# Self-attention slots: rounding of q and k behind the first exponential, copy of the first half behind the second

## The chip, the cores and the metric

One core of one Trainium2 chip runs the whole program. The metric is device time of one execution in microseconds (us). Its engines are TensorE (PE; its weight loads are shown as PEld), VectorE (DVE), ScalarE (ACT), GpSimd (POOL) and SyncE (SP), each of which runs its own list of instructions in the order of the program and waits on semaphores for the others.

## What is computed

Four transformer layers on x (8 batches of 256 tokens, 256 channels), each self-attention, cross-attention to a context of 77 tokens and a feed-forward part, and behind them one more cross-attention. Self-attention is what the change touches:

```python
for i in range(DEPTH):                        # 4 layers
    h = _ln(x, ln1_g[i], ln1_b[i])
    qkv = h @ w_qkv[i]
    q, k, v = jnp.split(qkv, 3, axis=-1)
    sa = _mha(_heads(q), _heads(k), _heads(v)) @ w_sa_o[i] + b_sa_o[i]
    x = sa + x
    ...                                       # cross-attention, feed-forward

def _mha(q, k, v):                            # 16 heads of 64
    attn = jax.nn.softmax(jnp.einsum('bhqd,bhkd->bhqk', q, k) * SCALE, axis=-1)
    out = jnp.einsum('bhqk,bhkd->bhqd', attn, v)
```

## The kernel before

All matmuls are done in a rounded format (fp32r). To keep accuracy a number is split into a rounded part ("hi") and the remainder ("lo"), and a product is three matmuls: hi with hi, hi with lo, lo with hi. The hi part is a copy with rounding (ScalarE or GpSimd), the lo part a subtraction (VectorE or GpSimd). That makes many small operations between matmuls, and each engine's order of them is written out by hand.

Self-attention goes batch by batch, and in a batch by 8 slots, numbered s = 0 to 7, one for each pair of heads. `batches` (L1301) calls a slot function for each engine: batch 0 in mode "first", batches 1 to 6 in a hardware loop ("steady"), batch 7 in mode "last", and one more slot 0 in mode "tail", which finishes the last pair while cross-attention begins. In slot s the kernel works at several pairs at once: scores, maxima and exponentials of pair s, projection of q and k for pair s + 1, transposes, rounding and the product with v for pair s - 1, and the output projection for pair s - 2. In slots 0, 1, 2, 3, 5 and 7 there is also a value projection (twice as long in 3 and 5). The layer norm of the next batch is spread over the slots: statistics in 1, normalization in 3, transposes and scaling in 4, splitting in 6.

What each engine does in a slot, in its order:

- TensorE, `a_slot_pe`: the transposes `turn(0)` of pair s - 1 (in slots 5 and 7 they were done at the end of the slot before), the scores of both heads (L572, into PSUM tiles `sc[0]` and `sc[1]`), in slot 4 the layer norm's transposes (`ln_turn`), the projection of q and k into `pj` (L264 to L266), `turn(1)` (L555), the product with v of head 0 `out_of(1, 0)` (L545, into `pv[0]`), the output projection into `po`, the value projection into `pv[1]`, in slots 4 and 6 the early transposes, and `out_of(1, 1)` (L545, into `pt[1]`). The scores wait for the second exponential of the slot before (`a_ex`, it frees `sc[1]`) and for the remainders of q and k (`pj_free`). `out_of(1, j)` waits for `lo(j)` (`a_pl`). The projection waits for the layer norm's remainder (`ln_hT`).
- ScalarE, `a_slot_act`: `hi(0)` (L638, rounds transposed probabilities), `exp(0)` (L652, two halves, each with a read of the accumulated sum), in slot 4 the layer norm's scaling `ln_raw_act` (L362), `hi(1)`, `halves_meet(1, 0)` (L643, copies half of the product of head 0 to the other partitions), `a_qk_act` (L479 and L480, rounded q and k from `pj` into `qkh`), `exp(1)`, the rounding of v (L514), `halves_meet(1, 1)`.
- VectorE, `a_slot_dve`: `top(0)` (L711, row maxima of the scores), `lo(0)` (L720), in slot 2 the residual addition (L784), `top(1)`, `inverse(0)` (L716, inverse of the sums), in slot 1 `ln_stats`, in slot 3 `ln_apply` (L337), `lo(1)`, `add(1, 0)` (L730), `a_qk_dve` (L484 and L486, remainders of q and k into `qkl`), in slot 6 `ln_lo` (L371, layer norm's remainder), `inverse(1)`, the remainder of v (L519), `add(1, 1)` (L730). `add(1, j)` waits for `halves_meet(1, j)`, and `inverse(j)` for `exp(j)`.
- GpSimd, `a_slot_pool`: `over_sum(0)` (L809, divides the probabilities, waits for `inverse(0)`), pieces of weights to be split (L406, L409), in slot 6 the rounding of the layer norm (L829), `over_sum(1)` (waits for `inverse(1)`), and the splitting of the output (L793, L798), which waits for `add(1, 1)`.

Of the kernel before, what the change touches and what calls it, by code (L numbers as in the profile page):

```python
# [99 lines left out]
def build(nc, x, ctx_t, mask, wts, par, rows, rows_f, out):  # L100
    with ExitStack() as ctx:
# [179 lines left out]
        def following(b, mode):  # L281

            return 0 if mode == "last" else b + 1
# [74 lines left out]
        def ln_raw_act(act, st, use):  # L358
            act.wait_ge(v_full, use)
            gb = pk[:, (st - 1) * 4:st * 4] if st else pn[:, :]  # L360
            for c in range(2):
                act.activation(htr[:, c, :], vb[:, c * S:(c + 1) * S], ACT.Identity, bias=gb[:, 2 + c:3 + c],  # L362
                               scale=gb[:, c:c + 1]).then_inc((v_hi, v_free)[c], 1)
# [87 lines left out]
        def low_hi(act, l, i):  # L451
            src, (hi, lo) = low_half(i)
            if i % 2 == 0:
                act.wait_ge(stg_in, (l * PER_LAYER + NA_HIGH + i // 2 - 2) * 16)
            act.activation(hi, src, ACT.Copy).then_inc(w_hi, 1)
# [171 lines left out]
        def a_slot_act(act, a, s, mode, b0=None):  # L627
            new, old = mode != "tail", (lambda k: s - k >= 0 or mode != "first")
            at = lambda k: old(k) and (new or s - k < 0)
            N = lambda k, j: a.heads + (s - k) * 2 + j + 1  # L630

            def hi(j):
                act.wait_ge(a_tp, N(1, j))
                if old(2):
                    act.wait_ge(a_pv, N(2, j))
                elif a.l:
                    act.wait_ge(c_f2, a.past)
                act.activation(pth[:, j, :], pt[j][:, :], ACT.Copy).then_inc(a_ph, 1)  # L638

            def halves_meet(k, j):  # L640
                act.wait_ge(a_pv, N(k, j))
                src, dst = (slice(D, P), slice(0, D)) if j == 0 else (slice(0, D), slice(D, P))
                act.activation(part[dst, :], head_bank(j)[src, :], ACT.Copy).then_inc(a_pc, 1)  # L643

            def exp(j):
                act.wait_ge(a_mx, N(0, j))
                if old(1):
                    act.wait_ge(a_tp, N(1, j))
                elif a.l:
                    act.wait_ge(c_gw, a.past)  # L650
                for q in range(2):
                    last = act.activation(prob[:, j, q * S:(q + 1) * S], sc[j][:, q * S:(q + 1) * S], ACT.Exp,  # L652
                                          bias=nmax[:, j, q:q + 1], accum_out=psums[:, j, q:q + 1])
                last.then_inc(a_ex, 1)

            if at(1):
                hi(0)
            if new:
                exp(0)
            if b0:  # L660
                b_exp_act(act, b0, 0, "first")
            if mode == "first" and s == 2:
                act.wait_ge(par_in, a.l * 32 + 32)
                act.wait_ge(pn_in, a.l * 16 + 16)
            if new and s == A_LN:
                ln_raw_act(act, 1 if mode == "last" else 0, a.vuses + A_LN_USE)
            if at(1):
                hi(1)
                halves_meet(1, 0)
            if mode == "first":  # L670
                for i in LOW_HI[a.l > 0].get(s, ()):
                    low_hi(act, a.l, i)
            if mode == "last" and s == 7:
                act.wait_ge(a_sc, a.heads + 2 * s)
                b_qk_act(act, 0, a.uses + NPAIR, 1)
            elif new:
                if old(1):
                    act.wait_ge(a_sc, a.heads + 2 * s)
                a_qk_act(act, (s + 1) % NPAIR, a.uses + s + 1)
            if b0:  # L680
                act.wait_ge(a_sc, a.heads)
                b_qk_act(act, 1, b0.uses + 1, 2)
            if new:
                exp(1)
            if new and s in A_V and not (s == 7 and mode == "last"):
                if old(2):
                    act.wait_ge(a_pv, N(2, 1))
                a_v_act(act, A_V[s], a.vuses + A_VNTH[s])
            if mode == "last" and s >= 6:
                act.wait_ge(a_pv, N(2, 1))  # L690
            if mode == "last" and s == 6:
                k_part_act(act, 0, a.vuses + A_VNTH[7], 0, KN)
            if mode == "last" and s == 7:
                k_part_act(act, 0, a.vuses + A_VNTH[7] + 1)
            if b0:
                act.wait_ge(a_pv, a.heads - 4)
                b_v_act(act, 0, b0.vuses + B_USE_OF["v", 0, 0])
            if at(1):
                halves_meet(1, 1)
            if mode == "first":  # L700
                for i in LOW_HI_END[a.l > 0].get(s, ()):
                    low_hi(act, a.l, i)

        def a_slot_dve(dve, a, s, mode, b, b0=None):
            new, old = mode != "tail", (lambda k: s - k >= 0 or mode != "first")
            at = lambda k: old(k) and (new or s - k < 0)
            N = lambda k, j: a.heads + (s - k) * 2 + j + 1

            def top(j):
                dve.wait_ge(a_sc, N(0, j))  # L710
                dve.tensor_reduce(nmax[:, j, 0:2], sc[j][:, :].rearrange("p (q k) -> p q k", q=2), AX.X, ALU.max,  # L711
                                  negate=True).then_inc(a_mx, 1)

            def inverse(j):
                dve.wait_ge(a_ex, N(0, j))
                dve.reciprocal(rsum[:, j, 0:2], psums[:, j, 0:2]).then_inc(a_rc, 1)  # L716

            def lo(j):
                dve.wait_ge(a_ph, N(1, j))
                dve.tensor_tensor(ptl[:, j, :], pt[j][:, :], f(pth[:, j, :]), ALU.subtract).then_inc(a_pl, 1)  # L720

            def add(k, j):
                p = (s - k) % NPAIR
                dve.wait_ge(a_pc, N(k, j))
                if j == 0 and old(k + 2):
                    dve.wait_ge(a_ol, a.pairs + (s - k) - 1)
                elif j == 0 and a.l:
                    dve.wait_ge(b_ol, a.past)
                r = slice(D * j, D * j + D)
                dve.tensor_tensor(otr[r, p % 2, :], head_bank(j)[r, :], part[r, :], ALU.add).then_inc(a_ot, 1)  # L730

            if new and s == 0 and mode == "first":
                a_v_dve(dve, A_V[7], a.vuses)
            if new:
                top(0)
            if b0:
                b_top_dve(dve, b0, 0)
            if at(1):
                lo(0)
            if b0:  # L740
                b_inverse_dve(dve, b0, 0)
            if s == 2 and mode != "first":
                residual(dve, a_op, a.pairs, a_xr, b - 1, a.biases)
            if new:
                top(1)
            if s == 0 and mode == "first" and a.l:
                residual(dve, c_f2, a.past, c_xr, B - 1, a.l * 24, pv[0])
            if new:
                inverse(0)
            if mode == "first" and s == 1 and a.l == 0:  # L750
                dve.wait_ge(x_next, 16)
            if mode == "first" and s == 7 and a.l == 0:
                dve.wait_ge(x_rest, 16)
            if new and s == 1:
                ln_stats(dve, following(b, mode), a.lns + 1)
            if new and s == 3:
                ln_apply(dve, following(b, mode), a.lns + 1)
            if at(1):
                lo(1)
                add(1, 0)  # L760
            if mode == "last" and s == 7:
                b_qk_dve(dve, 0, a.uses + NPAIR, 1)
            elif new:
                a_qk_dve(dve, (s + 1) % NPAIR, a.uses + s + 1)
            if b0:
                b_qk_dve(dve, 1, b0.uses + 1, 2)
            if new and s == 6:
                ln_lo(dve, a.lns + 1)
            if new:
                inverse(1)  # L770
            if new and s in A_V and not (s == 7 and mode == "last"):
                a_v_dve(dve, A_V[s], a.vuses + A_VNTH[s])
            if mode == "last" and s == 6:
                k_part_dve(dve, 0, a.vuses + A_VNTH[7], 0, KN)
            if mode == "last" and s == 7:
                k_part_dve(dve, 0, a.vuses + A_VNTH[7] + 1)
            if at(1):
                add(1, 1)
# [1245 lines left out]
```

## Time and profile before

| what | value |
|---|---|
| median of 3 runs | 3141.09 us (3140.87 to 3142.43) |
| the profiled execution, in all | 3141.5 us |
| its span (first to last instruction) | 3139.7 us |
| mean granted clock of TensorE | 0.998 |
| self-attention | 4 layers x 8 batches x 8 slots = 256 slots |

Busy time in the profile is that in which an engine had an instruction under way. TensorE's matmuls are pipelined, so it can be shown busy and yet not work at its peak; an instruction shown with "idle before" and a releaser is one that had to wait. In the timelines times are us from the span's start; an operation may start shortly before the end of the one ahead of it on its engine.

### The profile page before, as it was taken

The page shows a single profiled execution, that of the slowest core. Times are in us where ns is not written, and L with a number is a line of the kernel's source. Part 1 is how long each engine was busy: PE and PEld are TensorE (multiplying, and loading weights), DVE is VectorE, ACT ScalarE, POOL GpSimd, SP SyncE. Part 2 cuts the span into 40 slices and gives each one's busy share as a digit, 9 for nine tenths or more (in the row PEclk, how much of TensorE's full clock was granted, in tenths as well). Part 3 has the DMA queues.
Part 4 walks back from the last instruction along what each step waited for, and adds up shares of the span by engine and source line. Part 5 has one row for each costly group of instructions (what it writes and reads, how often), then busy time and mean ns, then how long its engine had stood idle before and what let it go on. Part 6 is the DMA issues. An engine that isn't in the chain of part 4 may idle for free.

```text
span 3139.7 us, 80389 instructions
## 1 busy us (share of the span) xinstructions
PE 3035.2 (97%) x25636; PEld 2890.8 (92%) x25636; DVE 2428.3 (77%) x5850; ACT 2473.2 (79%) x8153; POOL 2201.8 (70%) x2692
## 2 busy tenths in 40 slices
PE   7999999999999999999999999999999999999998
PEld 6999999998899999999899999999899999999877
DVE  6888888845888888864788888873788888883577
ACT  6888888867888888876788878886788888996655
POOL 6777767777777767777777766777777776778311
PEclk9999999999999999999999999999999999999999
DMA  3000011101000001100100001110100001111200
GB/s 101 21 7 13 7 31 32 32 24 40 21 13 7 14 20 37 32 23 33 35 7 13 13 13 31 39 23 28 40 14 10 10 14 30 32 35 42 69 14 14
DMA packets 94390, 81.15 MB, mean 26 GB/s; under 512 B 76720, under 2 KB 80816, under 8 KB 94128
## 3 DMA queue, kind: packets, MB, share of 16 engines
q1 hardware_dynamic: 92400, 76.23, 8.8%
q8 instruction: 141, 2.31, 0.3%
q10 hardware_dynamic: 1728, 1.61, 0.2%
q14 instruction: 121, 0.99, 0.1%
HBM read 55.26 MB, written 2.10 MB: 18 GB/s over the span
## 4 chain that ended last, share of the span: by engine, by line
PE 71%; ACT 11%; issue 7%; DVE 6%; POOL 4%; DMA 1%; ACTq 0%; POOLq 0%; SPq 0%; DVEq 0%
PE sc L572 7%; PE pj L264 6%; PE pt L555 5%; PE pj L265 5%; PE pj L266 5%; PE pv L264 3%; PE pv L266 3%; PE pv L265 3%; PE pt L963 3%; PE po L264 3%; PE po L265 3%; PE po L266 3%; PE sc L266 3%; PE sc L264 3%; PE sc L265 3%
## 5 line engine op out<-in xcount | busy, mean ns | idle before, releaser
L809 POOL TENSOR_TENSOR prob<-prob,rsum 128x512 f32<-128x512 f32 x512 | 535.4, 1046 | 373.3 <-DVE rsum L716 371.8
L652 ACT ACTIVATE prob<-sc,nmax 128x256 f32<-128x256 f32 x1024 | 478.0, 477 | 189.6 <-DVE nmax L711 189.4
L720 DVE TENSOR_TENSOR ptl<-pt,pth 128x512 fp32r<-128x512 f32 x512 | 352.8, 689 | 135.3 <-ACT pth L638 127.2
L798 POOL TENSOR_TENSOR otl<-otr,oth 128x256 fp32r<-128x256 f32 x512 | 378.2, 739 | 40.2
L793 POOL TENSOR_TENSOR oth<-otr,ones 128x256 fp32r<-128x256 f32 x512 | 342.0, 668 | 52.1 <-DVE otr L730 44.4
L711 DVE TENSOR_REDUCE nmax<-sc 128x2 f32<-128x512 f32 x512 | 351.1, 686 | 22.2 <-PE sc L572 13.8
L638 ACT ACTIVATE pth<-pt 128x512 fp32r<-128x512 f32 x512 | 306.8, 599 | 74.1 <-PE pt L555 67.8
L1047 ACT ACTIVATE prob<-sc,nmax 128x77 f32<-128x77 f32 x1024 | 319.1, 324 | 18.1 <-DVE nmax L1098 10.6
L264 PE MATMUL pj<-hTh,w0h 128*128 128x256 f32 x1024 | 316.0, 309 | 6.1 <-DVE hTl L371 3.2
L555 PE MATMUL pt<-ident,prob 128*128 128x128 f32 x2048 | 309.8, 274 | 7.1 <-POOL prob L809 6.0
L1158 POOL TENSOR_TENSOR prob<-prob,rsum 128x308 f32<-128x308 f32 x256 | 179.1, 700 | 195.1 <-DVE rsum L1093 194.6
L266 PE MATMUL pj<-hTh,w0l 128*128 128x256 f32 x1024 | 290.9, 284 | 0.0
L265 PE MATMUL pj<-hTl,w0h 128*128 128x256 f32 x1024 | 290.6, 284 | 0.0
L1076 ACT ACTIVATE part<-pv 64x256 f32<-64x256 f32 x512 | 194.2, 379 | 81.0 <-PE pv L1000 70.9
L555 PEld LDWEIGHTS pt<-ident,prob 128*128 128x128 f32 x2048 | 235.3, 141 | 15.2 <-POOL prob L809 14.9
L1278 POOL TENSOR_TENSOR ptl<-prob,pth 128x256 fp32r<-128x256 f32 x256 | 188.4, 737 | 85.9 <-ACT pth L1247 82.7
L1134 DVE TENSOR_TENSOR otr<-pv,part 64x256 f32<-64x256 f32 x512 | 215.0, 420 | 20.0 <-ACT part L1076 6.5
L264 PEld LDWEIGHTS pj<-hTh,w0h 128*128 128x128 f32 x1024 | 195.5, 191 | 36.4 <-issue 4.3
L652 ACT ACTIVATION_READ_ACCUMULATOR prob<-sc,nmax 128x1 f32 x1024 | 211.4, 206 | 0.0
L1047 ACT ACTIVATION_READ_ACCUMULATOR prob<-sc,nmax 128x1 f32 x1024 | 207.6, 203 | 0.0
L572 PE MATMUL sc<-qkh 64*128 64x256 f32 x1024 | 172.5, 330 | 28.0 <-ACT prob L652 26.3
L265 PEld LDWEIGHTS pj<-hTl,w0h 128*128 128x128 f32 x1024 | 196.3, 192 | 0.0
(306 smaller groups left out, 12351.5 us busy)
## 6 DMA issues: line engine op xcount, KB each, us to landing
staged<-in_wts SPq DMA_DIRECT2D x82, 512.0 KB, 3.6
kbk<-w0h SPq DMA_DIRECT2D x192, 39.0 KB, 2.0
kbk<-w0l SPq DMA_DIRECT2D x192, 39.0 KB, 2.0
landed<-in_wts SPq DMA_DIRECT2D x13, 512.0 KB, 6.5
kbk<-w1h SPq DMA_DIRECT2D x64, 39.0 KB, 2.0
kbk<-w1l SPq DMA_DIRECT2D x64, 39.0 KB, 2.0
out_y<-otr SPq DMA_DIRECT2D x8, 256.0 KB, 2.1
xres<-in_x SPq DMA_DIRECT2D x1, 1536.0 KB, 9.7
```

The lines of the kernel that those rows point to most:

```text
L264: pe.matmul(o, wh, mh, start=start, stop=False, skip_group_check=lint)
L265: pe.matmul(o, wh, ml, start=False, stop=False, skip_group_check=lint)
L266: return pe.matmul(o, wl, mh, start=False, stop=stop, skip_group_check=lint)
L555: last = pe.transpose(pt[j][:, kt * S + q * P:kt * S + (q + 1) * P], prob[:, j, q * S + kt * P:q * S + (kt + 1) * P], ident[:, :])
L572: last = pe.matmul(sc[j][:, q * S:(q + 1) * S], w[r, s % 2, qs], m[r, s % 2, ks], start=n == 0, stop=n == 2)
L652: last = act.activation(prob[:, j, q * S:(q + 1) * S], sc[j][:, q * S:(q + 1) * S], ACT.Exp, bias=nmax[:, j, q:q + 1], accum_out=psums[:, ...
L711: dve.tensor_reduce(nmax[:, j, 0:2], sc[j][:, :].rearrange("p (q k) -> p q k", q=2), AX.X, ALU.max, negate=True).then_inc(a_mx, 1)
L720: dve.tensor_tensor(ptl[:, j, :], pt[j][:, :], f(pth[:, j, :]), ALU.subtract).then_inc(a_pl, 1)
L793: pool.tensor_tensor(oth[:, m, :], otr[:, m, :], ones[:, :].to_broadcast([P, S]), ALU.mult)\
L798: pool.tensor_tensor(otl[:, m, :], otr[:, m, :], f(oth[:, m, :]), ALU.subtract)\
L809: pool.tensor_tensor(v, v, rsum[:, j, 0:2].unsqueeze(2).to_broadcast([P, 2, S]), ALU.mult).then_inc(a_nm, 1)
L1047: last = act.activation(prob[:, m, k * KC:(k + 1) * KC], sc[m][:, q * 2 * KP + j * KP:q * 2 * KP + j * KP + KC], ACT.Exp, bias=nmax[:, m, ...
```

## The change

The two files differ in the order of calls in `a_slot_act` and `a_slot_dve`; TensorE's and GpSimd's lists are the same. On ScalarE `a_qk_act` now stands directly behind `exp(0)`, then come `hi(1)`, the splitting of weights in layer-first batches (`low_hi`), `exp(1)`, `halves_meet(1, 0)`, and in slot 4 the scaling `ln_raw_act`. On VectorE `a_qk_dve` stands behind `inverse(0)`, then come `lo(1)`, the layer norm's statistics (slot 1) or normalization (slot 3), `inverse(1)`, in slot 6 `ln_lo`, and `add(1, 0)`.

```diff
--- before.py
+++ after.py
@@ -662,14 +662,6 @@
             if mode == "first" and s == 2:
                 act.wait_ge(par_in, a.l * 32 + 32)
                 act.wait_ge(pn_in, a.l * 16 + 16)
-            if new and s == A_LN:
-                ln_raw_act(act, 1 if mode == "last" else 0, a.vuses + A_LN_USE)
-            if at(1):
-                hi(1)
-                halves_meet(1, 0)
-            if mode == "first":
-                for i in LOW_HI[a.l > 0].get(s, ()):
-                    low_hi(act, a.l, i)
             if mode == "last" and s == 7:
                 act.wait_ge(a_sc, a.heads + 2 * s)
                 b_qk_act(act, 0, a.uses + NPAIR, 1)
@@ -680,8 +672,17 @@
             if b0:
                 act.wait_ge(a_sc, a.heads)
                 b_qk_act(act, 1, b0.uses + 1, 2)
+            if at(1):
+                hi(1)
+            if mode == "first":
+                for i in LOW_HI[a.l > 0].get(s, ()):
+                    low_hi(act, a.l, i)
             if new:
                 exp(1)
+            if at(1):
+                halves_meet(1, 0)
+            if new and s == A_LN:
+                ln_raw_act(act, 1 if mode == "last" else 0, a.vuses + A_LN_USE)
             if new and s in A_V and not (s == 7 and mode == "last"):
                 if old(2):
                     act.wait_ge(a_pv, N(2, 1))
@@ -751,23 +752,24 @@
                 dve.wait_ge(x_next, 16)
             if mode == "first" and s == 7 and a.l == 0:
                 dve.wait_ge(x_rest, 16)
-            if new and s == 1:
-                ln_stats(dve, following(b, mode), a.lns + 1)
-            if new and s == 3:
-                ln_apply(dve, following(b, mode), a.lns + 1)
-            if at(1):
-                lo(1)
-                add(1, 0)
             if mode == "last" and s == 7:
                 b_qk_dve(dve, 0, a.uses + NPAIR, 1)
             elif new:
                 a_qk_dve(dve, (s + 1) % NPAIR, a.uses + s + 1)
             if b0:
                 b_qk_dve(dve, 1, b0.uses + 1, 2)
+            if at(1):
+                lo(1)
+            if new and s == 1:
+                ln_stats(dve, following(b, mode), a.lns + 1)
+            if new and s == 3:
+                ln_apply(dve, following(b, mode), a.lns + 1)
+            if new:
+                inverse(1)
             if new and s == 6:
                 ln_lo(dve, a.lns + 1)
-            if new:
-                inverse(1)
+            if at(1):
+                add(1, 0)
             if new and s in A_V and not (s == 7 and mode == "last"):
                 a_v_dve(dve, A_V[s], a.vuses + A_VNTH[s])
             if mode == "last" and s == 6:
```

## Rows read from the trace of the kernel before

**Rows 1.** The page, busy time, share of the span and instructions of each engine.

```profile
PE 3035.2 (97%) x25636; PEld 2890.8 (92%) x25636; DVE 2428.3 (77%) x5850; ACT 2473.2 (79%) x8153; POOL 2201.8 (70%) x2692
```

**Rows 2.** By stretch, a batch without slot 3: from:to, length, busy per engine.

```profile
220.52:226.43 5.91, 5.88 (x55) 5.51 (x54) 4.75 (x12) 4.73 (x16) 3.43 (x4) 1.00 0.00 0
226.43:232.35 5.92, 5.92 (x52) 5.57 (x52) 5.63 (x17) 5.01 (x16) 5.60 (x6) 1.00 0.00 0
232.35:238.16 5.81, 5.81 (x53) 5.51 (x53) 5.37 (x12) 4.70 (x16) 4.31 (x7) 1.00 0.00 0
...
244.69:250.91 6.22, 5.68 (x53) 5.23 (x52) 4.79 (x11) 5.20 (x17) 4.43 (x5) 1.00 0.00 0
250.91:257.43 6.52, 6.52 (x59) 6.22 (x60) 4.73 (x12) 5.30 (x16) 5.21 (x6) 1.00 0.27 80
257.43:263.16 5.73, 5.37 (x48) 4.83 (x47) 4.94 (x11) 4.38 (x15) 3.86 (x5) 1.00 0.00 0
263.16:268.98 5.82, 5.82 (x52) 5.52 (x53) 4.86 (x12) 4.66 (x15) 3.38 (x4) 1.00 0.00 0
```

**Rows 3.** Table of waits: engine, line, releaser: us in total, times, longest.

```profile
PEld sc L572 <- ACT prob L652: 39.6, 98, 0.7
...
PEld sc L572 <- DVE qkl L486: 13.3, 34, 0.8
```

**Rows 4.** Timeline, ScalarE in slot 6: start, us, engine, line, operation, [idle before <-releaser].

```profile
259.17 0.48 ACT L652 ACTIVATE prob<-sc,nmax 128x256 f32<-128x256 f32 x1 [0.92 <-DVE nmax L711]
...
261.54 0.38 ACT L479 ACTIVATE qkh<-pj 128x256 fp32r<-128x256 f32 x1
...
262.08 0.48 ACT L652 ACTIVATE prob<-sc,nmax 128x256 f32<-128x256 f32 x1
...
262.89 0.22 ACT L652 ACTIVATION_READ_ACCUMULATOR prob<-sc,nmax 128x1 f32 x1
```

**Rows 5.** Timeline, VectorE in slot 6.

```profile
258.44 0.69 DVE L711 TENSOR_REDUCE nmax<-sc 128x2 f32<-128x512 f32 x1
259.16 0.69 DVE L720 TENSOR_TENSOR ptl<-pt,pth 128x512 fp32r<-128x512 f32 x1
259.77 0.68 DVE L711 TENSOR_REDUCE nmax<-sc 128x2 f32<-128x512 f32 x1
...
262.23 0.42 DVE L484 SCALAR_TENSOR_TENSOR qkl<-pj,qkh 128x256 fp32r<-128x256 f32 x1
...
262.90 0.68 DVE L371 TENSOR_TENSOR hTl<-norm,hTh 128x512 fp32r<-128x512 f32 x1
```

**Rows 6.** Timeline, GpSimd in slot 6.

```profile
261.60 1.04 POOL L829 TENSOR_TENSOR hTh<-norm,ones 128x512 fp32r<-128x512 f32 x1
```

**Rows 7.** Tile norm (min/median/max ns, start); then timelines.

```profile
L337 DVE TENSOR_SCALAR norm<-xres,mv,rstd x2: 397/766/1135, 241.3 to 241.6; 128x256 f32 x2
...
241.42 1.13 POOL L809 TENSOR_TENSOR prob<-prob,rsum 128x512 f32<-128x512 f32 x1 [0.62 <-DVE rsum L716]
...
657.17 0.74 POOL L1278 TENSOR_TENSOR ptl<-prob,pth 128x256 fp32r<-128x256 f32 x1
...
657.70 0.76 DVE L371 TENSOR_TENSOR hTl<-norm,hTh 128x512 fp32r<-128x512 f32 x1 [3.09 <-ACT hTh L367]
```

**Rows 8.** Timelines: VectorE residual in slot 2, ScalarE scaling in slot 4.

```profile
234.70 0.68 DVE L784 TENSOR_TENSOR xres<-po,xres 128x512 f32 x1
...
247.34 1.02 ACT L362 ACTIVATE norm<-pv,pn 128x256 f32<-128x256 f32 x2
```

**Rows 9.** Timeline, TensorE in slots 0 and 1, and end of slot 6's projection.

```profile
223.31 0.36 PE L545 MATMUL pv<-pth,vhl 128*128 128x256 f32 x1
...
225.31 0.28 PE L545 MATMUL pt<-pth,vhl 128*128 128x256 f32 x1
...
231.25 0.39 PE L545 MATMUL pt<-pth,vhl 128*128 128x256 f32 x1
...
259.75 0.28 PE L266 MATMUL pj<-hTh,w0l 128*128 128x256 f32 x1
```

## The prediction

> **What bounds the kernel now.** I read the page first. TensorE is busy for 97% of the span and the other three engines for 70 to 79% [rows 1], so only what makes TensorE wait, or lets it wait less, can move the time. The change touches the self-attention slots alone (256 of them, 4 layers of 8 batches of 8 slots, one pair of heads each). Next I read one steady batch of layer 0, cut at the instants when a slot's scores start on TensorE; the other steady batches repeat these lengths, some 48.4 us for the eight slots. Slots 2 and 7 take 5.81 and 5.82 us with TensorE busy all through. Slots 4 and 6 have holes: 5.68 busy of 6.22, and 5.37 of 5.73 [rows 2]. The table of waits says what ends the holes before the scores: the exponentials of the slot before, on ScalarE, and more rarely the rounding remainder of q and k on VectorE [rows 3]. That is what the change goes at. A look at TensorE's order shows two more places where it takes something from VectorE in mid-slot: the first product of probabilities and values, which starts 2.79 us after the scores (223.31 - 220.52) and needs `lo(0)`, and the second, which starts after 4.79 us (225.31 - 220.52) and needs `lo(1)` [rows 9].
>
> **Rates for the walk.** I count from S, the start of a slot's scores, and take all steps from slot 6, where S is 257.43. `top(0)` starts at S+1.01; `lo(0)` 0.72 behind it, `top(1)` 0.61 behind that, and the next VectorE step 0.60 later [rows 5]. ScalarE's first exponential starts 0.73 behind `top(0)` [rows 4, 5] and frees the engine about 0.92 later; a block of exponentials ends 1.03 after its start (262.08 to 262.89 + 0.22) [rows 4]. The projection of the next q and k ends at 259.75 + 0.28, S+2.60 [rows 9]. The two q/k copies occupy ScalarE for 0.54 (261.54 to 262.08), and VectorE's first remainder starts 0.69 behind their start; the next VectorE operation behind both remainders starts 0.67 later (262.23 to 262.90) [rows 4, 5]. A subtraction lasts 0.69. From VectorE to TensorE I add 0.06.
>
> **Part 1: q/k copies and remainders moved up.** Nothing is added or removed, 2 ScalarE and 2 VectorE operations per slot change place; no DMA moves. ScalarE used to wait after the first exponential for the transposes. The copies fill that hole, so the second exponential ends near S+4.85 where it ended at S+5.68 in slot 6 (263.11). The remainders end near S+4.1, long before the next scores want them. So the waits of [rows 3] go. What is late next is `lo(1)`, for it now stands behind the remainders. In a plain slot the copies start at S+2.65, the remainders at 3.34, `lo(1)` at 4.01, it ends at 4.70 and TensorE has it at 4.76, just under the 4.79 at which it is wanted: slots 0 and 1 become 5.80 (gains 0.11 and 0.12; in slot 1 the layer-norm statistics no longer stand ahead of `lo(1)`). This margin is 0.03.
>
> Slot 2 is not plain: the residual addition sits ahead of `top(1)` [rows 8]; with its 0.68, as long as `top(1)`, its step is about 0.59 too. The chain is 1.09 + 0.72 + 0.61 + 0.59 + 0.60 + 0.08 + 0.67 = 4.36, `lo(1)` ends at 5.05, TensorE has it at 5.11 and not at 4.79. It starts at 1.09 because in slot 1 the statistics now stand ahead of `add(1,0)` and `add(1,1)`. A late start of these products costs another 0.08, as slot 1 shows now: they start at 231.25, S+4.82, only 0.03 late, and the slot is 0.12 longer than its neighbours [rows 2, 9]. Slot 2 loses 0.40.
>
> Slot 4: its projection ends 0.39 later, since the layer norm's transposes stand ahead. Copies at 3.03, `lo(1)` ends at 5.08, products at 5.14. From such a start to the next scores slot 1 needs 1.10, 0.44 of it transposes that slots 4 and 6 have done earlier, so 0.66 to 0.67 here: 5.81, not 6.22, a gain of 0.41. Slot 6: products at 4.76, 5.42, not 5.73, a gain of 0.31. Slot 3 has twice the value projection ahead of the second products, and stays.
>
> **Part 2: `halves_meet(1,0)` and the layer norm's scaling behind the second exponential.** The copy (0.38) is not urgent. The scaling `ln_raw_act` (1.02 for both halves, [rows 8]) used to stand early in slot 4; now `halves_meet(1,1)` is queued behind it, behind that `add(1,1)`, and in VectorE's queue `top(0)` of slot 5. Walk of slot 4: copies 3.03, `hi(1)` 3.58, exponential 4.20 to 5.23, copy to 5.63, scaling to 6.68, `halves_meet(1,1)` to 7.08, `add(1,1)` to 7.54, `top(0)` at 7.57. That is 1.76 in slot 5, where 1.01 was possible. `lo(0)` ends at 1.76 + 0.72 + 0.69 = 3.17, TensorE has it at 3.23, wanted at 2.79. Slot 5 loses 0.46.
>
> **Part 3: the inverse moved ahead of `ln_lo` in slot 6.** Now GpSimd's rounding of the layer norm (L829) runs from S+4.17 to 5.21 [rows 6], `ln_lo` (L371) runs when VectorE reaches it, and only then comes the inverse that lets GpSimd divide. In the new order the inverse is through at about 4.89 + 0.17 = 5.06, so GpSimd's division `over_sum(1)` is ready at 5.13 and starts back to back behind L829, at 5.17, while `ln_lo` gets L829's signal at 5.25. Both read SBUF, `ln_lo` two tensors from it. What the trace shows of such pairs: of the two L337 in a slot 3 one took 397 ns and the other 1135, with GpSimd's division beside it from 241.42 to 242.55; and `ln_lo` itself, started at 657.70 with a GpSimd operation still on to 657.91, took 0.76 instead of 0.68 [rows 7, 5]. So the VectorE operation stands until about 0.13 before the GpSimd one ends. Here that end is 5.17 + 1.04 = 6.21, and `ln_lo` ends at 6.76, not 5.93.
> The Trainium skill (SBUF — State Buffer, Who interferes with whom) says that VectorE and GpSimd share one pair of ports, that a VectorE instruction with two SBUF inputs contends with a GpSimd one that reads SBUF, and of the two-port modes that whoever issues first has the pair for the whole instruction. Taken whole for this pair, `ln_lo` would end at 6.90, and the loss of slot 7 below would be 1.32; the trace's 0.76 bears the shorter wait out.
> Behind `ln_lo` stand `add(1,0)` and `add(1,1)` (0.44, then 0.46 with its gap), so `top(0)` of slot 7 comes at 6.68 + 0.44 + 0.46 = 7.58, which is 2.16 there (slot 6 is 5.42 long). The next projection gets its input at 6.82 - 5.42 = 1.40, not 0.90, but this is hidden by the next: `lo(0)` arrives at 3.63, not 2.79; copies at 2.16 + 0.73 + 0.92 = 3.81, `lo(1)` ends 2.05 later at 5.86, products at 5.91, next scores 1.10 later: 7.00, not 5.82. Slot 7 loses 1.18.
>
> **Sum.** Per steady batch -0.11 - 0.12 + 0.40 - 0.41 + 0.46 - 0.31 + 1.18 = +1.09 us. 28 batches (steady and last ones) give +30.5. The four first batches have waits of their own for weights, which hide the loss of slot 5; I take +0.5 for each, with bounds of 0 and 1.1. The tail slot between self- and cross-attention comes once per layer; its copies only change places, and I put it at nothing. Together +32.5 on the span of 3139.7, 3172.2; the run of that span took 3141.5 in all, and the median is 3141.1, so 3173.6, called 3174.
>
> **Rivals.** (a) `ln_lo` wins: if the second exponential of slot 6 ends more than 0.12 later than walked, VectorE has reached `ln_lo` first and GpSimd waits, which nobody feels. Then `top(0)` of slot 7 is at 1.35, its `lo(1)` ends at 5.03, the slot takes 6.19 and loses 0.37: +0.28 per batch, times 28 is 8, and 1 for the first batches: 3150. Against it: the order of the two signals is 0.08 to 0.12 apart in the walk, for it: that is little. (b) Faster: `top(0)` in slot 5 comes by S+1.32, because ScalarE's tail in slot 4 is shorter than my sum of seven steps; then slot 5 loses nothing, and with `ln_lo` first it is 0.28 - 0.46 = -0.18 per batch, times 32 is -6: 3135. The rows give 1.02 for the scaling and 0.38 for each copy, so 0.44 is hard to find. (c) The margin of 0.03 in slots 0 and 1 is missed, by 0.1 in each: 0.18 with its surcharge, for both +0.3 to 0.4 per batch, 3182 to 3185. For it speaks how small the margin is, against it that `lo(1)` is reached by a chain whose steps repeat to 0.01. (d) The moves cancel within 0.2%, about what a measurement of this kernel can tell from no change: slot 2 and slot 7 lose half of what I say and (a) holds: about 3142. That the program does not do what it says is not open: the queues run in program order.
>
> **Chances.** The forecast with its margins kept 0.45; (c) on top of it 0.18; (a) 0.19; (d) 0.10; (b) 0.08. Faster by over 0.2%: 0.08, within: 0.10, slower: 0.82. The range has to take in (a) and most of (c): 3146 to 3184.
>
> **What would show it.** In a steady batch: no wait of the scores for the exponentials; `lo(1)` ending the idle time of TensorE in slots 2, 4 and 6, `lo(0)` in slots 5 and 7; slot lengths 5.8, 5.8, 6.2, 6.5, 5.8, 7.0, 5.4, 7.0; L371 with a duration near 1.5 us in the 28 to 32 batches of self-attention, and GpSimd's division starting before it. If L371 stays at 0.68, (a) is right. If slot 5 is 6.5 long, part 2 is wrong.

## The result, and the profile after

The changed kernel takes 3172.5 us (median) against 3140.8 before; the ratio is 1.0102 with a 95% interval of 1.009 to 1.0114. It is slower by 32 us; forecast were 3174 us and a range of 3146 to 3184. One of the six executions of the changed kernel took 10112.9 us, for no reason that its record shows, and is left out of the ratio. The profiled execution has a span of 3170.9 us, 31.2 more than before, at nearly the same granted clock of TensorE (0.999, before 0.998).

The first line of the page, which answers to [rows 1]: TensorE is shown busy for 27 us more with the same 25636 matmuls, so its busy share (97% in both) doesn't tell the two kernels apart.

```profile
PE 3062.6 (97%) x25636; PEld 2893.0 (91%) x25636; DVE 2436.7 (77%) x5850; ACT 2439.9 (77%) x8153; POOL 2194.4 (69%) x2692
```

The table by stretch, slots 0 to 7 of a steady batch of layer 0 (from:to, length, then busy time of TensorE, its weight loads, VectorE, ScalarE, GpSimd, as in [rows 2]):

```profile
223.08:228.95 5.87, 5.87 (x54) 5.56 (x53) 4.71 (x12) 4.67 (x16) 3.40 (x5) 1.00 0.00 0
228.95:234.80 5.85, 5.85 (x53) 5.55 (x52) 5.06 (x16) 4.69 (x16) 4.89 (x7) 1.00 0.00 0
234.80:240.91 6.11, 6.07 (x54) 5.56 (x53) 5.71 (x14) 4.73 (x16) 4.56 (x7) 1.00 0.00 0
240.91:247.43 6.52, 6.52 (x59) 6.22 (x58) 5.39 (x13) 4.77 (x16) 4.73 (x6) 1.00 0.00 0
247.43:253.23 5.80, 5.73 (x51) 5.23 (x50) 4.79 (x11) 4.53 (x15) 4.33 (x6) 1.00 0.00 0
253.23:260.07 6.84, 6.79 (x59) 6.25 (x58) 4.73 (x12) 5.84 (x18) 5.04 (x6) 1.00 0.25 77
260.07:265.49 5.42, 5.39 (x48) 4.86 (x47) 4.69 (x11) 4.14 (x14) 3.85 (x6) 1.00 0.00 0
265.49:272.54 7.05, 6.34 (x54) 5.58 (x53) 6.43 (x13) 5.06 (x16) 4.09 (x5) 1.00 0.00 0
sum 49.46, PE 48.56 PEld 44.81 DVE 41.51 ACT 38.44 POOL 34.89; mean PE 6.07 PEld 5.60 DVE 5.19 ACT 4.80 POOL 4.36
```

Against [rows 2], slots 4 and 6 have become shorter (6.22 to 5.80, 5.73 to 5.42), as less stands ahead of the second exponential on ScalarE. Slots 2, 5 and 7 have become longer (5.81 to 6.11, 6.52 to 6.84, 5.82 to 7.05). The batch is 49.46 us long, 1.0 us more than before, and there are 32 batches.

The table of waits. The scores' waits for the exponentials and for the remainders of q and k, both in [rows 3], are gone from its upper part; the costliest waits of TensorE for another engine are now for `lo(1)` and `lo(0)` (L721) and for the layer norm's remainder (L371):

```profile
PEld pt L545 <- DVE ptl L721: 23.4, 72, 0.8
PEld pv L545 <- DVE ptl L721: 21.4, 44, 1.4
PE pj L264 <- DVE hTl L371: 18.3, 36, 4.0
```

The largest loss begins in slot 6, whose scores start at 260.07. VectorE's timeline there (start, duration):

```profile
264.81 0.17 DVE L717 RECIPROCAL rsum<-psums 128x2 f32<-128x2 f32 x1
265.32 1.51 DVE L371 TENSOR_TENSOR hTl<-norm,hTh 128x512 fp32r<-128x512 f32 x1 [0.34 <-POOL hTh L831]
266.75 0.41 DVE L731 TENSOR_TENSOR otr<-pv,part 64x256 f32<-64x256 f32 x1
267.19 0.43 DVE L731 TENSOR_TENSOR otr<-pt,part 64x256 f32<-64x256 f32 x1
267.65 0.69 DVE L712 TENSOR_REDUCE nmax<-sc 128x2 f32<-128x512 f32 x1
```

And GpSimd's:

```profile
264.25 1.04 POOL L831 TENSOR_TENSOR hTh<-norm,ones 128x512 fp32r<-128x512 f32 x1
265.24 1.04 POOL L811 TENSOR_TENSOR prob<-prob,rsum 128x512 f32<-128x512 f32 x1
```

`ln_lo` (L371) took 0.68 us in [rows 5]. It takes 1.51 now, with GpSimd's division (L811) started 0.08 us ahead of it, and it ends 0.55 us after that division. So it is in all 32 batches (1.51 us in each). Everything that stands behind it on VectorE moves: `top(0)` (L712) of slot 7 starts at 267.65, 2.16 us after its scores, where 1.01 is possible.

The second chain, ScalarE in slot 4, whose scores start at 247.43:

```profile
251.01 0.61 ACT L638 ACTIVATE pth<-pt 128x512 fp32r<-128x512 f32 x1
251.49 0.49 ACT L652 ACTIVATE prob<-sc,nmax 128x256 f32<-128x256 f32 x1
...
252.95 1.02 ACT L362 ACTIVATE norm<-pv,pn 128x256 f32<-128x256 f32 x2
254.00 0.38 ACT L643 ACTIVATE part<-pt 64x256 f32<-64x256 f32 x1
```

and behind it VectorE:

```profile
254.40 0.43 DVE L731 TENSOR_TENSOR otr<-pt,part 64x256 f32<-64x256 f32 x1 [1.03 <-ACT part L643]
254.86 0.69 DVE L712 TENSOR_REDUCE nmax<-sc 128x2 f32<-128x512 f32 x1
255.59 0.69 DVE L721 TENSOR_TENSOR ptl<-pt,pth 128x512 fp32r<-128x512 f32 x1
```

The scaling (L362) holds back the second copy (L643), this `add(1,1)` (L731), this `top(0)` (254.86, 1.63 us into slot 5) and this `lo(0)`, which ends at 256.28; TensorE wanted it at 253.23 + 2.79 = 256.02, and starts that product at 256.33, which is nearly the 0.32 by which slot 5 has grown:

```profile
256.33 0.39 PE L545 MATMUL pv<-pth,vhl 128*128 128x256 f32 x1
```

### The profile page after: what moved, and what is told of

It reads as the page before. It is cut to its first block, busy times and chain, and to the rows that moved or that the text cites. A ratio compares the mean times of both kernels' runs of the same rounds, so it can differ in the third digit from the quotient of the medians.

```text
span 3170.9 us, 80390 instructions
## 1 busy us (share of the span) xinstructions
PE 3062.6 (97%) x25636; PEld 2893.0 (91%) x25636; DVE 2436.7 (77%) x5850; ACT 2439.9 (77%) x8153; POOL 2194.4 (69%) x2692
## 4 chain that ended last, share of the span: by engine, by line
PE 65%; issue 10%; ACT 9%; DVE 8%; POOL 7%; DMA 1%; POOLq 0%; DVEq 0%; ACTq 0%; SPq 0%
PE pj L264 5%; PE sc L572 4%; PE pj L265 4%; PE pj L266 4%; PE pt L555 4%; PE pv L264 4%; PE pv L266 3%; PE pv L265 3%; PE pt L965 3%; PE po L264 3%; PE po L265 3%; PE po L266 3%; PE sc L266 3%; PE sc L264 3%; PE sc L265 3%
## 5 line engine op out<-in xcount | busy, mean ns | idle before, releaser
L811 POOL TENSOR_TENSOR prob<-prob,rsum 128x512 f32<-128x512 f32 x512 | 532.6, 1040 | 275.8 <-DVE rsum L717 275.3
L712 DVE TENSOR_REDUCE nmax<-sc 128x2 f32<-128x512 f32 x512 | 350.9, 686 | 51.9 <-PE sc L572 45.3
L721 DVE TENSOR_TENSOR ptl<-pt,pth 128x512 fp32r<-128x512 f32 x512 | 351.1, 686 | 18.8 <-ACT pth L638 11.2
L652 ACT ACTIVATION_READ_ACCUMULATOR prob<-sc,nmax 128x1 f32 x1024 | 219.4, 214 | 0.0
L1049 ACT ACTIVATION_READ_ACCUMULATOR prob<-sc,nmax 128x1 f32 x1024 | 207.7, 203 | 0.0
L266 PEld LDWEIGHTS pj<-hTh,w0l 128*128 128x128 f32 x1024 | 195.4, 191 | 0.0
```

The lines of the kernel that those rows point to most:

```text
L266: return pe.matmul(o, wl, mh, start=False, stop=stop, skip_group_check=lint)
L811: pool.tensor_tensor(v, v, rsum[:, j, 0:2].unsqueeze(2).to_broadcast([P, 2, S]), ALU.mult).then_inc(a_nm, 1)
L1049: last = act.activation(prob[:, m, k * KC:(k + 1) * KC], sc[m][:, q * 2 * KP + j * KP:q * 2 * KP + j * KP + KC], ACT.Exp, bias=nmax[:, m, ...
```

## The experiments

All are edits of the changed kernel, except e7, which is one of the kernel before. The theory: slot 7 is long because `ln_lo` stands behind GpSimd's division at an access to SBUF that the two engines share; slot 5 because of the scaling on ScalarE; slots 0, 1, 2, 4 because `lo(1)` stands behind the remainders of q and k.

### e1: `ln_lo` ahead of the inverse again

```diff
-            if new:
-                inverse(1)
             if new and s == 6:
                 ln_lo(dve, a.lns + 1)
+            if new:
+                inverse(1)
```

> The changed kernel with one pair of calls back in the old order: ln_lo ahead of inverse(1) in slot 6. Port theory (ln_lo stands 0.8 us because GpSimd's division got the shared access to SBUF first): L371 falls from 1.51 to 0.68 us, slot 7 from 7.05 to about 6.26, 32 times 0.79 is 25 us, 3147 us. Rival (ln_lo is slow because of whatever ScalarE and TensorE do at that point of the new schedule): L371 stays near 1.5, slot 7 changes by 0.1 us, 3169 us or more.

Measured: 3149.7 us, ratio 1.003 (1.0018 to 1.0041). Four `ln_lo` of the steady batches of layer 0 (min/median/max in ns):

```profile
L371 DVE TENSOR_TENSOR hTl<-norm,hTh x4: 691/692/693, 212.9 to 359.1; 128x512 fp32r<-128x512 f32 x4
```

In batches 2 to 6 of all layers slot 7 takes 6.25 to 6.35 us (7.00 to 7.09 in the changed kernel), and no other slot moves by more than 0.02; in batch 1 slot 0 becomes 0.14 to 0.18 longer. So 23 of the 32 us hang on the order of these two calls. That alone doesn't say whether the order costs, or the neighbour on GpSimd.

### e2: GpSimd held, on a count that was already reached

```diff
                     pool.tensor_tensor(hTh[:, :, :], htr[:, :, :], ones[:, :].unsqueeze(2).to_broadcast([P, 2, S]),
                                        ALU.mult).then_inc(ln_hh, 1)
+                    pool.wait_ge(ln_hT, a.lns + 1 + GIVEN)
                 over_sum(1)
```

> The changed kernel with VectorE's order left as it is; GpSimd alone waits in slot 6, ahead of over_sum(1), until ln_lo is done. Port theory: L371 0.68 us, the division starts about 0.7 us later and nobody feels it, slot 7 6.2 us, 32 times 0.86 is 27 us, 3145 us. Rival (the order on VectorE costs the time, not what GpSimd does beside it): L371 stays at 1.5, and with the division later still the time is 3172 us or more.

Measured: 3173.1 us, ratio 1.0104 (1.0087 to 1.0121), slot 7 at 7.01 to 7.06 in batches 2 to 6 of layer 0. The count is that of the layer norm of the batch before, so nothing was held: my mistake, and no evidence for the rival. It serves as a repeat of the changed kernel, 0.6 us from its median.

### e5: GpSimd held, on the count of this batch

```diff
+                    pool.wait_ge(ln_hT, a.lns + 2 + GIVEN)
                 over_sum(1)
```

> The run e2_gpsimd_held waited for a count of ln_lo that is already reached a batch earlier, so it changed nothing (3173.1 us, a repeat of the changed kernel). Here the count is one higher, that of this batch's ln_lo. Port theory: L371 0.68 us, GpSimd's division behind it, slot 7 about 6.2 us instead of 7.05, 3145 us. Rival (the order on VectorE costs the time): L371 stays at 1.5 and slot 7 at 7.0 or more, 3172 us or more.

Measured: 3148.0 us, ratio 1.002 (1.0011 to 1.003). VectorE in slot 6:

```profile
261.54 0.69 DVE L371 TENSOR_TENSOR hTl<-norm,hTh 128x512 fp32r<-128x512 f32 x1 [0.35 <-POOL hTh L831]
```

GpSimd, its division now behind that:

```profile
260.46 1.04 POOL L831 TENSOR_TENSOR hTh<-norm,ones 128x512 fp32r<-128x512 f32 x1
262.39 1.04 POOL L811 TENSOR_TENSOR prob<-prob,rsum 128x512 f32<-128x512 f32 x1 [0.89 <-DVE hTl L371]
```

VectorE's order is that of the changed kernel, GpSimd does the same work later, and 25 us are back, with slot 7 at 6.19 to 6.28 in batches 2 to 6. The order on VectorE costs nothing by itself; what GpSimd does beside `ln_lo` does.

### e6: the same neighbour, but one SBUF input

```diff
             if new and s == 6:
-                ln_lo(dve, a.lns + 1)
+                dve.wait_ge(ln_hh, a.lns + 2)
+                dve.tensor_tensor(hTl[:, :, :], pj[:, :].rearrange("p (c s) -> p c s", c=2), f(hTh[:, :, :]),
+                                  ALU.subtract).then_inc(ln_hT, 1)
```

> The changed kernel, all orders left as they are; in slot 6 the subtraction of ln_lo takes its first operand from the PSUM tile pj (free then) instead of from htr in SBUF, so that it has one SBUF input, as L721 has. It leaves out the layer norm's true remainder. Port theory: with GpSimd's division still starting 0.07 us ahead of it, it lasts 0.69 us and not 1.51, slot 7 about 6.2, 3145 us. Rival (any VectorE operation stands at that point, for the division's reads or for the signal it waits on): 1.5 us, 3172 us.

Measured: 3147.6 us, ratio 1.002 (1.0011 to 1.0029). VectorE (the subtraction is L771 here):

```profile
262.70 0.69 DVE L771 TENSOR_TENSOR hTl<-pj,hTh 128x512 fp32r<-128x512 f32 x1 [0.35 <-POOL hTh L833]
```

GpSimd:

```profile
262.63 1.04 POOL L813 TENSOR_TENSOR prob<-prob,rsum 128x512 f32<-128x512 f32 x1
```

The division starts 0.07 us ahead, as in the changed kernel, and lies beside the whole subtraction; the subtraction takes 0.69 us. All that has changed is where its first operand comes from. So the wait is for the reading of a second operand from SBUF, and neither for GpSimd's signal nor for the moment in the schedule.

### e7: the kernel before, inverse first

The same two calls as in e1, exchanged the other way in the kernel before.

> The kernel before with only inverse(1) ahead of ln_lo in slot 6. There the inverse has to wait for exponentials that end 0.9 us later than in the changed kernel, so GpSimd gets its signal about 0.15 us after ln_lo has started. Port theory: VectorE is first, L371 stays at 0.68 us, GpSimd's division behind it takes 1.4 to 1.5 us instead of 1.04, and nobody waits for that: 3141 us within 2. Rival (the order inverse, ln_lo costs time by itself): 0.8 us per batch, 3166 us.

Measured: 3144.6 us, ratio 1.0008 (0.9999 to 1.0017). VectorE in slot 6:

```profile
265.40 0.17 DVE L716 RECIPROCAL rsum<-psums 128x2 f32<-128x2 f32 x1 [0.15 <-ACT prob L652]
265.48 0.67 DVE L371 TENSOR_TENSOR hTl<-norm,hTh 128x512 fp32r<-128x512 f32 x1
```

GpSimd:

```profile
265.64 1.41 POOL L809 TENSOR_TENSOR prob<-prob,rsum 128x512 f32<-128x512 f32 x1 [0.74 <-DVE rsum L716]
```

Here `ln_lo` starts 0.16 us before the division. It keeps its 0.67 us, and the division is stretched from 1.04 to 1.41; slot 7 takes 5.88 us, 0.06 more than before. So it is in 28 of the 32 batches. In the four layer-first ones the race goes the other way, as in layer 1, where GpSimd's rounding comes later and the inverse is through before it ends:

```profile
797.91 1.04 POOL L809 TENSOR_TENSOR prob<-prob,rsum 128x512 f32<-128x512 f32 x1
797.98 1.51 DVE L371 TENSOR_TENSOR hTl<-norm,hTh 128x512 fp32r<-128x512 f32 x1 [0.26 <-POOL hTh L829]
```

There slot 7 takes 6.46 to 6.61 us where it took 5.89 to 6.14. I had expected 3141 within 2, which left these batches out. The profiled execution is 3.4 us longer than that of the kernel before (3143.1 to 3139.7); its four layer-first batches are 3.5 longer, 2.2 of that in slot 7. So exchanging the two calls costs little in the kernel before and 23 us in the changed one: what had moved is the second exponential, whose earlier end lets the division start first in every batch.

### e3: the scaling at the end of slot 4

```diff
             if at(1):
                 halves_meet(1, 0)
-            if new and s == A_LN:
-                ln_raw_act(act, 1 if mode == "last" else 0, a.vuses + A_LN_USE)
             ...
             if at(1):
                 halves_meet(1, 1)
+            if new and s == A_LN:
+                ln_raw_act(act, 1 if mode == "last" else 0, a.vuses + A_LN_USE)
```

> The changed kernel with the layer norm's scaling (ln_raw_act) at the very end of ScalarE's slot 4, behind halves_meet(1,1). My theory of slot 5 (the scaling delays halves_meet(1,1), this add(1,1), this top(0) and lo(0) of slot 5): top(0) starts 1.01 after the scores where it now starts at 1.63; hi(0) now stands behind the scaling and lo(0) arrives at about 2.90, so slot 5 goes from 6.84 to about 6.65, 32 times 0.19 is 6 us, 3166 us. Rival (slot 5 is late for another reason, or the scaling costs the same wherever it stands): slot 5 stays at 6.84, 3172 us.

Measured: 3164.6 us, ratio 1.0077 (1.006 to 1.0093). Slots 4 and 5 in the table by stretch:

```profile
245.83:251.63 5.80, 5.74 (x51) 5.22 (x50) 4.79 (x11) 4.25 (x14) 4.33 (x6) 1.00 0.00 0
251.63:258.17 6.54, 6.54 (x59) 6.24 (x58) 4.73 (x12) 5.90 (x18) 5.07 (x6) 1.00 0.21 80
```

Slot 5 is back at its full-speed length, 6.54 with TensorE busy all through, and in batches 2 to 6 all other slots stay; the layer-first batches of layers 1 to 3 gain nothing. 7.9 us of the loss come from where the scaling stands. I had forecast 6.65 for it, as `hi(0)` now stands behind the scaling; that still came in time.

### e4: `lo(1)` ahead of the remainders

```diff
+            if at(1):
+                lo(1)
             if mode == "last" and s == 7:
                 b_qk_dve(dve, 0, a.uses + NPAIR, 1)
             elif new:
                 a_qk_dve(dve, (s + 1) % NPAIR, a.uses + s + 1)
             ...
-            if at(1):
-                lo(1)
```

> The changed kernel with lo(1) ahead of the remainders of q and k on VectorE; ScalarE's order stays new. Theory (lo(1) behind the remainders is what slots 0, 1, 2, 4 pay): slots 0 and 1 to 5.80, slot 2 from 6.10 to 5.81, slot 4 from 5.80 to about 5.66, slot 6 from 5.42 to 5.33. In slot 6 the remainders then end at about S+5.2 and push the inverse to 5.1, so ln_lo starts ahead of GpSimd's division: L371 0.68, slot 7 about 6.1. Together 1.6 us per batch, 3122 us, below the kernel before. If GpSimd still comes first, only 0.8 us per batch: 3148 us. Rival (the remainders late again hold up the next scores): slots 4 and 6 grow above 5.8 and 5.5, 3150 us or more.

Measured: 3147.5 us, ratio 1.0021 (1.0011 to 1.0031), 25 us better than the changed kernel, but 25 short of what I expected. Slots 0 and 1 are 5.80 and 5.81, slot 4 is 5.69, slot 6 5.33 and slot 7 6.14 with `ln_lo` at 692 ns: as forecast, and the remainders behind `lo(1)` hold up no scores. (In the four layer-first batches `ln_lo` still takes 1.51 us, and slot 7 6.92 to 6.98.) Slot 2 went from 6.11 to 6.18 and slot 5 from 6.84 to 6.95. VectorE in slot 2, whose scores start at 232.67:

```profile
233.71 0.43 DVE L731 TENSOR_TENSOR otr<-pt,part 64x256 f32<-64x256 f32 x1
234.17 0.69 DVE L712 TENSOR_REDUCE nmax<-sc 128x2 f32<-128x512 f32 x1
234.90 0.69 DVE L721 TENSOR_TENSOR ptl<-pt,pth 128x512 fp32r<-128x512 f32 x1
```

In slot 1 the statistics and the remainders now both stand behind `lo(1)`, `add(1,1)` (L731) ends 1.47 us into slot 2, and `top(0)` starts at 1.50 and not at 1.01. I had overlooked that. In slot 5, 5.69 + 6.95 is the same 12.64 as 5.80 + 6.84 in the changed kernel: I take it that its end hangs on ScalarE's chain through slot 4, and that what slot 4 gains, slot 5 gives back until the scaling is moved; e8, with the scaling last, has 5.69 and 6.53.

### e8: combined

ScalarE in the new order with the scaling last in slot 4 (e3). VectorE in the order of the kernel before, in which `lo(1)` stands ahead of the remainders, the statistics fill the hole ahead of `lo(1)`, and `ln_lo` is ahead of the inverse; only `add(1, 0)` is moved, since its copy comes later. Against the kernel before, VectorE's list differs by this:

```diff
             if at(1):
                 lo(1)
-                add(1, 0)
             ...
             if new:
                 inverse(1)
+            if at(1):
+                add(1, 0)
```

> The new order on ScalarE with the layer norm's scaling last in slot 4, and the old order on VectorE but for add(1,0), which stays behind inverse(1): q and k copied early, lo(1) ahead of their remainders, statistics in the hole ahead of lo(1), ln_lo ahead of the inverse. Theory: slots 5.80, 5.80, 5.81, 6.52, 5.69, 6.53, 5.33, 6.1 are 47.6 us, 0.85 below the batch before, 32 times that is 27 us: 3114 us. If the layer norm chain in slot 6 and 7 costs 0.3 more, 3124. Rival (the gains of slots 4 and 6 come only with the remainders early): 3141 us.

Measured: 3120.0 us, ratio 0.9931 (0.9917 to 0.9944) against the kernel before. Slots 0 to 7:

```profile
216.98:222.78 5.80, 5.80 (x54) 5.50 (x53) 4.66 (x12) 4.74 (x16) 3.47 (x5) 1.00 0.00 0
222.78:228.58 5.80, 5.80 (x53) 5.50 (x52) 5.33 (x17) 4.72 (x16) 5.51 (x7) 1.00 0.00 0
228.58:234.39 5.81, 5.81 (x53) 5.50 (x52) 5.24 (x13) 4.72 (x16) 3.98 (x7) 1.00 0.00 0
234.39:240.92 6.53, 6.53 (x60) 6.23 (x59) 5.84 (x14) 4.86 (x16) 5.10 (x6) 1.00 0.00 0
240.92:246.61 5.69, 5.69 (x51) 5.22 (x51) 4.48 (x11) 4.25 (x14) 4.01 (x5) 1.00 0.00 0
246.61:253.14 6.53, 6.53 (x60) 6.23 (x59) 4.66 (x12) 5.91 (x18) 5.45 (x6) 1.00 0.28 80
253.14:258.46 5.32, 5.29 (x47) 4.82 (x46) 4.43 (x10) 4.14 (x14) 3.58 (x5) 1.00 0.00 0
258.46:264.67 6.21, 6.10 (x53) 5.56 (x52) 5.38 (x14) 4.89 (x16) 3.77 (x5) 1.00 0.00 0
```

TensorE has hardly a hole left except in slot 7, which at 6.21 is still 0.39 longer than before. The lengths are those expected but for 0.1 in slot 7, 3 us in 32 batches; the other half of the miss (3120, not 3114) lies in the layer-first batches, which gain nothing in layers 1 to 3 (50.6 to 51.4 us, 50.4 to 50.8 before). So ScalarE's new order, in which less stands ahead of the second exponential, is worth 21 us once the rest is arranged around it. The loss came from what was moved along.

How much of the 21 us the copies of q and k bring is not shown. In the kernel before, two things stand between `hi(1)` and the second exponential of slot 6:

```profile
260.51 0.60 ACT L638 ACTIVATE pth<-pt 128x512 fp32r<-128x512 f32 x1 [0.32 <-PE pt L555]
261.13 0.38 ACT L643 ACTIVATE part<-pv 64x256 f32<-64x256 f32 x1
```

the copy `halves_meet(1, 0)` (261.13 to 261.54) and the copies of q and k (261.54 to 262.08, [rows 4]). The change moves both, and no run moves one alone. By these starts each is worth 0.4 to 0.5 us there, and slot 6 has become 0.41 shorter, so either alone may have done in that slot.

### e9: `add(1,0)` ahead of `ln_lo` in slot 6

```diff
+            if at(1) and s == 6:
+                add(1, 0)
             if new and s == 6:
                 ln_lo(dve, a.lns + 1)
             if new:
                 inverse(1)
-            if at(1):
+            if at(1) and s != 6:
                 add(1, 0)
```

> e8_combined with add(1,0) ahead of ln_lo in slot 6 alone. In e8_combined slot 7 takes 6.2 us: add(1,0) and add(1,1) stand behind ln_lo, top(0) of slot 7 starts 1.49 us after its scores and lo(0) comes 0.3 late for TensorE. Theory: add(1,0) fits ahead of ln_lo, its copy being done 0.1 before, top(0) comes 0.17 us earlier, 32 times 0.17 is 5 us: 3115 us. Rival (ln_lo itself, now 0.23 later, holds up the projection of slot 7 or falls behind GpSimd's division): slot 7 stays at 6.2 or grows, 3120 us or more.

Measured: 3119.7 us, ratio 0.9931 (0.9917 to 0.9944). In layer 0 slot 7 goes from 6.21 to 6.12, about half of what I expected, and in layers 1 to 3 it stays at 6.21, as the rival had it; the time is the same as e8's within what the measurement resolves. `top(0)` of slot 7 still starts 1.40 us after the scores in layer 0 and 1.49 in layer 1, where 1.01 is possible.

## Why the prediction was right, and where it was off

**Slot by slot.** Forecast were 5.80, 5.80, 6.21, 6.52, 5.81, 6.98, 5.42, 7.00; measured 5.87, 5.85, 6.11, 6.52, 5.80, 6.84, 5.42, 7.05. The sum, 49.54, is 0.08 above the measured 49.46. Part of that is luck: terms of 0.05 to 0.14 cancel. The forecast also took slot 0 as 5.91 before in every steady batch. That holds for most of them in layers 0 and 2; in layers 1 and 3 it took 5.81, so there was nothing to gain there, and it became 0.05 longer.

**Part 3, the collision in slot 6,** was the term that decided between 3150 and 3174. The forecast had `ln_lo` end at S+6.76; it ends at 265.32 + 1.51 = 266.83, S+6.76. e1, e5 and e6 take the cause away in three ways, by VectorE's order, by GpSimd's time and by the operand, and give 3149.7, 3148.0 and 3147.6, which is where rival (a) had put the kernel without it (3150). e7 shows the opposite outcome of the same race in 28 batches, and this one in 4. The Trainium skill (SBUF — State Buffer, Who interferes with whom) has VectorE with two SBUF inputs contend with a GpSimd instruction that reads SBUF, and VectorE with at most one such input, outside the two-port modes, not at all; it adds that the order of issue decides who is blocked. e6 (0.69 us beside the division) and e7 (1.41 for the division) agree. A hold for the whole division, which would have ended `ln_lo` at S+6.90, is not what happened: the wait was 0.14 shorter. Of the two rows that I took for such a wait only the one of `ln_lo` (0.76 us) is of this kind: L337 reads one tensor from SBUF, and what its 1135 ns waited for no run here separates.

**Part 2, the scaling,** was right in its cause, as e3 shows. Its size was off: I let `top(0)` of slot 5 start at 1.76, it started at 1.63. The step that failed is that from `hi(1)` to the second exponential, which I took as 0.62 (4.20 - 3.58). It is 0.48 (251.01 to 251.49), so slot 5 lost 0.32 and not 0.46.

**Part 1, the copies,** gained 0.42 in slot 4 and 0.31 in slot 6, where 0.41 and 0.31 were forecast. For slot 2 the chain held, but its start of 1.09 was wrong: `top(0)` starts at 235.81, S+1.01. VectorE works from `lo(1)` of slot 1 (232.96, its S+4.01, as walked) to the end of `add(1,1)` (235.74) with hardly a gap, so what stands between them took 0.08 less than I had booked. The loss was 0.30, not 0.40. That this loss comes from the remainders ahead of `lo(1)` is supported by e8, where slot 2 takes 5.81 with both `lo(1)` and the statistics back in their places; e4, which moves `lo(1)` alone, did not show it, as the slot was late for another reason. In slots 0 and 1 the margin of 0.03 was too thin: the second products start on time, at 227.88, S+4.80, but the slots take 5.85 to 5.87. That is 0.12 per batch, a third of the price of rival (c), and e4 and e8 with 5.80 confirm that `lo(1)` was the reason.

**The edges.** For the layer-first batches I took +0.5 us each, with the loss of slot 5 hidden by waits for weights. In layers 1 to 3 they went from 50.4 to 50.8 us before to 51.8 to 52.1, by 1.15 to 1.45: slot 7 loses 1.20 there and slot 5 0.37 to 0.50, so these waits hide little of either. In layer 0 that batch became 1.5 us shorter, after a start 1.3 us later. Together the start and these batches give +3.7 where +2.0 was forecast, and all the rest +27.5 where 28 batches were to give +30.5. That the span came within 1.3 us of the forecast (3170.9, 3172.2) owes something to these two misses.

## What to carry to other kernels

When operations are reordered on one engine, list the pairs of operations on different engines that newly lie beside each other, and not only the waits that are removed: here an early exponential was worth 21 us (e8), and cost 23 by letting GpSimd start 0.08 us ahead of a VectorE subtraction with two SBUF inputs. Look at each kind of stretch by itself, as the same order lost that race in 4 batches and won it in 28 (e7). Everything queued behind a late operation counts, not only who waits for it: a scaling that nobody needed for two more slots delayed the next slot's first operation through three in-order queues. A margin of 0.03 us in such a walk should be booked as a loss, as it was one here (0.12 us per batch in two slots).

## What the runs showed of the hardware

- VectorE's subtraction of two SBUF tensors (128x512, 0.68 us alone) takes 1.51 us when GpSimd's product of 1.04 us has started 0.08 us before it, and ends 0.55 us behind that. With one operand from PSUM it takes 0.69 beside the same product (e6). Started 0.16 us first, it keeps 0.67, and GpSimd's product takes 1.41 (e7).
- On ScalarE `hi(1)` takes 0.61 us, and the exponential behind it starts 0.48 us after the start of `hi(1)`, so the two overlap by 0.13. In the kernel before, the copy `halves_meet(1, 0)` stood between the two; it starts 0.62 us after `hi(1)` (260.51 to 261.13), behind its end, and that was the step I had taken. Moving that copy away gave 0.14 us that I hadn't counted.
- In the changed kernel's setup, whose order is the same as before, the same collision happened by chance. VectorE:

```profile
9.89 2.04 DVE L371 TENSOR_TENSOR hTl<-norm,hTh 128x512 fp32r<-128x512 f32 x1 [0.69 <-ACT hTh L367]
```

  beside GpSimd:

```profile
9.87 1.50 POOL L1912 TENSOR_TENSOR cTl<-prob,cTh 128x624 fp32r<-128x624 f32 x1
```

  In the trace of the kernel before, GpSimd's operation came 0.3 us later (10.19), after a transfer that landed later, and `ln_lo` took 0.78. This is 1.3 us at the start of one execution, decided by a DMA.
